# A Mamba block and a mixture of experts on one core: two batches of 1024 tokens, one after the other, become four chunks of 512 in one pipeline

### Which function is being tuned?

```python
# x: (2, 1024, 128); _layernorm(eps 1e-5); N = 2048 tokens, E = 8 experts, k = N / E = 256
x = x + _layernorm(_L0_attn_ref(_layernorm(x), ...))
x = x + _layernorm(_L0_ffn_ref(_layernorm(x), ...))

def mamba(xn, ...):                                  # D_INNER 256, D_STATE 16, D_CONV 4, DT_RANK 64
    x_in, z = split(einsum('btd,ed->bte', xn, in_proj_w))
    x_conv = silu(sum(conv_w[:, k] * x_pad[:, k:k + t, :] for k in range(4)) + conv_b)
    dt_low, B_ssm, C_ssm = split(einsum('bte,fe->btf', x_conv, x_proj_w))
    dt = softplus(einsum('btr,er->bte', dt_low, dt_proj_w) + dt_proj_b)
    A = -exp(A_log)
    def step(h, inp):                                # lax.scan over the tokens of a batch
        dt_t, B_t, C_t, u_t = inp                    # u is x_conv
        h = h * exp(dt_t[..., None] * A) + (dt_t * u_t)[..., None] * B_t[:, None, :]
        return h, einsum('bes,bs->be', h, C_t)
    y = (ys + x_conv * D) * silu(z)
    return einsum('bte,de->btd', y, out_proj_w)

def _L0_attn_ref(x, ...):
    x = x + mamba(rmsnorm(x), ...)
    return x + einsum(square(relu(einsum(rmsnorm(x), c_fc_w))), c_proj_w)

def _L0_ffn_ref(x, ...):                             # every expert takes its 256 likeliest tokens
    route_prob = softmax(xf @ Ws + bs).T
    route_vals, routes = top_k(route_prob, k)
    out = (gelu(xf[routes] @ W1 + b1) @ W2 + b2) * route_vals[..., None]
    return zeros((N, D)).at[routes.reshape(-1)].add(out.reshape(-1, D))
```

### What does the change do?

- The work runs in four chunks of 512 tokens (two per batch). Only the first chunk is projected before the scans; the projection, convolution and softplus of the following chunks and the output stages of the preceding ones are placed between the steps of a chunk, at fixed steps. There are 64 steps of half the length. The last state of each scan of a batch's first chunk is copied by ScalarE and starts the scan of its second chunk. The decays go to three rotating PSUM banks of 512, and the ring of input terms has 6 places instead of 4.
- GpSimd takes 40 products with C of 128x512 (9 of 16 steps, 13 in the last chunk) where it took 16 of 128x1024, and the softplus sums of chunks 1 to 3.
- The convolution becomes four accumulating matmuls, with input weights multiplied by the tap beforehand.
- The search compares 16-bit keys: five rounds on the upper 15 bits, five on the lower 15.
- The experts' rows are added to two arrays in DRAM, even and odd experts apart; the two are added on VectorE at the end.

```diff
-    RING = 4
+    RING = 6
+    BANKS = 3
+    AHEAD = 2
...
+    STEPS = NC * NS
+    POOLED = [k for k in range(STEPS) if 1 <= k % NS <= (9 if k < STEPS - NS else 13)]
+
+    bc_dram = nc.dram_tensor("bc_rows", (NC, 2, NS, CH), F32, kind="Internal").ap()
 
     ROW = DM + E
     xb_dram = nc.dram_tensor("ffn_in_rows", (N, ROW), F32, kind="Internal").ap()
-    fin_dram = nc.dram_tensor("ffn_sum_rows", (N, DM), F32, kind="Internal").ap()
+    SUMS = 2
+    fin_dram = [nc.dram_tensor(f"ffn_sum_rows{i}", (N, DM), F32, kind="Internal").ap() for i in range(SUMS)]
...
+        def state_bank(j):
+            return PS[:, 2 + j % BANKS, :]
+
+        YB, POST, PRE, WARM = 0, 5, 6, 1
+
+        def pooled_until(k):
+            return sum(1 for p in POOLED if p <= k)
...
+            def load_bc(k):
+                c, s = divmod(k, NS)
+                if s == 0:
+                    sp.wait_ge(s_bc_stored, 16 * (c + 1))
+                if k >= RING:
+                    sp.wait_ge(s_half_done, H * (k - RING + 1))
+                    if pooled_until(k - RING):
+                        sp.wait_ge(s_times_c_on_pool, pooled_until(k - RING))
+                sp.dma_start(BC[:, k % RING, :, :], bc_dram[c, :, s, :].unsqueeze(0).broadcast_to([P, 2, CH])
+                             ).then_inc(s_bc_slot_loaded[k % RING], 16)
...
+            def tail_difference(c):
+                pool.wait_ge(s_softplus_head, c + 1)
+                pool.wait_ge(s_softplus_log, c + 1)
+                pool.tensor_tensor(rest[:, :, :], log_part[:, :, :], rest[:, :, :], ALU.subtract).then_inc(s_tail_difference, 1)
+
+            def softplus(c):
+                pool.wait_ge(s_tail_bounded, c + 1)
+                pool.wait_ge(s_dt_taken, H * (c + 1))
+                pool.tensor_tensor(DT[:, c % 2, :, :], DT[:, c % 2, :, :], rest[:, :, :], ALU.add).then_inc(s_dt, 1)
+
+            def dt_u(c):
+                pool.wait_ge(s_dt, c + 1)
+                pool.tensor_tensor(DU[:, c % 2, :, :], DT[:, c % 2, :, :], XC[:, c % 2, :, :], ALU.mult).then_inc(s_dt_u, 1)
...
+            def input_term(k):
+                c, s = divmod(k, NS)
+                if s == 0:
+                    pool.wait_ge(s_dt_u, c + 1)
+                pool.wait_ge(s_bc_slot_loaded[k % RING], 16 * (k // RING + 1))
+                if k >= RING:
+                    pool.wait_ge(s_y_summed, k - RING + 1)
+                pool.tensor_tensor(DB[:, k % RING, :, :], DU[:, c % 2, :, :],
+                                   BC[:, k % RING, 0, :].unsqueeze(1).broadcast_to([P, H, CH]), ALU.mult
+                                   ).then_inc(s_input_term, 1)
 
             def second_half_times_c(k):
+                c, s = divmod(k, NS)
+                pool.wait_ge(s_half_done, H * k + 2)
+                if c % HC == 0:
+                    pool.wait_ge(s_carry, H * ((c // HC) * NS + s) + 2)
+                pool.tensor_tensor(DB[:, k % RING, 1, :], DB[:, k % RING, 1, :], BC[:, k % RING, 1, :], ALU.mult
+                                   ).then_inc(s_times_c_on_pool, 1)
...
+            for k in range(AHEAD):
+                input_term(k)
+            for k in range(STEPS):
+                c, s = divmod(k, NS)
+                if k - 1 in POOLED:
+                    second_half_times_c(k - 1)
+                if k + AHEAD < STEPS:
+                    input_term(k + AHEAD)
...
+                if c + 1 < NC:
+                    if s == 10:
+                        tail_difference(c + 1)
+                    if s == 12:
+                        softplus(c + 1)
+                    if s == 13:
+                        dt_u(c + 1)
+                elif s == 15:
+                    scale_and_shift(0, c - 1)
+            scale_and_shift(1, NC - 2)
+            rms_scales(NC - 1)
+            scale_and_shift(0, NC - 1)
+            scale_and_shift(1, NC - 1)
...
-                pool.wait_ge(s_scattered, CLEARED + e * 32)
+                pool.wait_ge(s_scattered[e % SUMS], CLEARED + (e // SUMS) * 32)
                 for j in range(SH):
                     pool.indirect_dma_start(
-                        out=fin_dram[:, :], out_offset=bass.IndirectOffsetOnAxis(ap=idx[:, e, j:j + 1], axis=0),
-                        in_=ost[e % 2][:, j, :], in_offset=None, compute_op=ALU.add).then_inc(s_scattered, 16)
+                        out=fin_dram[e % SUMS][:, :], out_offset=bass.IndirectOffsetOnAxis(ap=idx[:, e, j:j + 1], axis=0),
+                        in_=ost[e % 2][:, j, :], in_offset=None, compute_op=ALU.add).then_inc(s_scattered[e % SUMS], 16)
...
+            def silus(c):
+                act.wait_ge(s_conv_taken, H * (c + 1))
+                act.activation(XC[:, c % 2, :, :], XC[:, c % 2, :, :], ACT.Silu).then_inc(s_x_conv, 1)
+                act.wait_ge(s_z_taken, H * c)
+                act.activation(SZ[:, c % 3, :, :], SZ[:, c % 3, :, :], ACT.Silu).then_inc(s_gate_silu, 1)
...
+            def decay(j):
+                k, h = divmod(j, H)
+                c, s = divmod(k, NS)
+                if j >= BANKS:
+                    act.wait_ge(s_half_done, j - BANKS + 1)
+                    old, old_h = divmod(j - BANKS, H)
+                    old_c, old_s = divmod(old, NS)
+                    if old_c % HC == 0:
+                        state = DB[:, old % RING, 1, :] if old in POOLED and old_h == 1 else state_bank(j - BANKS)
+                        act.copy(carry[:, old_h, old_s:old_s + 1], state[:, CH - 1:CH]).then_inc(s_carry, 1)
+                        act.wait_ge(s_carry, H * ((old_c // HC) * NS + old_s) + old_h + 1)
+                if s == 0:
+                    act.wait_ge(s_dt, c + 1)
+                act.activation(state_bank(j), DT[:, c % 2, h, :], ACT.Exp, scale=aneg[:, h, s:s + 1]).then_inc(s_decay, 1)
...
+            act.wait_ge(s_x_dbl, 1)
+            for k in range(STEPS):
+                c, s = divmod(k, NS)
+                for h in range(H):
+                    decay(H * k + h)
+                if c == 0:
+                    if s in (3, 5, 9, 11):
+                        ln1((3, 5, 9, 11).index(s))
+                if c + 1 < NC:
+                    if s == 1:
+                        silus(c + 1)
+                    if s == 4:
+                        take_x_dbl(c + 1)
+                    if s == 6:
+                        take_dt(c + 1, 0)
+                        take_dt(c + 1, 1)
+                    if s == 7:
+                        exponential(c + 1)
+                    if s == 8:
+                        logarithm(c + 1)
...
+                if c + 2 < NC:
+                    if s == 10:
+                        take_turned_x(c + 2)
+                    if s == 12:
+                        take_conv(c + 2, 0)
+                    if s == 13:
+                        take_conv(c + 2, 1)
+                    if s == 14:
+                        take_z(c + 2, 0)
+                    if s == 15:
+                        take_z(c + 2, 1)
+                if c == NC - 1 and s == 15:
+                    second_norm(c - 1)
...
+            def scan(j):
+                nonlocal states_kept
+                k, h = divmod(j, H)
+                c, s = divmod(k, NS)
+                bank, term = state_bank(j), DB[:, k % RING, h, :]
+                dve.wait_ge(s_decay, j + 1)
+                if h == 0:
+                    dve.wait_ge(s_input_term, k + 1)
+                first = 0.0
+                if c % HC:
+                    dve.wait_ge(s_carry, H * ((c // HC) * NS + s) + h + 1)
+                    first = carry[:, h, s:s + 1]
+                if k in POOLED and h == 1:
+                    dve.tensor_tensor_scan(term, bank, term, first, ALU.mult, ALU.add).then_inc(s_half_done, 1)
...
+            routing_constants()
+            for k in range(STEPS):
+                c, s = divmod(k, NS)
+                for h in range(H):
+                    scan(H * k + h)
+                if c + 1 < NC and s == 8:
+                    log_argument(c + 1)
+                if c + 1 < NC and s == 11:
+                    tail_bound(c + 1)
+                if c >= 1:
+                    if s == 0:
+                        gate(c - 1)
+                    if s == 3:
+                        residual(c - 1)
+                if c >= 2:
+                    if s == 1:
+                        second_stats(c - 2)
+                    if s == 5:
+                        third_stats(c - 2)
+                    if s == 11:
+                        take_logits(c - 2)
+                if c == NC - 1 and s == 14:
+                    second_stats(c - 1)
 
             c = NC - 1
-            dve.wait_ge(s_ln2_scales, 4)
+            gate(c)
...
+            prob_bits = LG[:, :, :].bitcast(I32).rearrange("p e t -> p t e")
+            dve.tensor_scalar(bits[:, 0, :, :], prob_bits, PART_BITS, None, ALU.logical_shift_right)
+            dve.tensor_scalar(bits[:, 1, :, :], prob_bits, PART_MAX, None, ALU.bitwise_and)
+            dve.drain()
```

(164 more changed lines are left out.)

904 lines of the change are left out of this document (370 added, 534 removed).

### What does the profiler show before the change?

How to read it: one execution, slowest core, us unless ns; L and a number is a source line. 1 busy time by engine, 2 the same in 40 slices (tenths; PEclk the granted TensorE clock), 3 DMA queues, 4 the chain that set the end, 5 groups by cost and what they waited for, 6 DMA issues and landing times.

```text
span 472.4 us, 3662 instructions
## 1 busy us (share of the span) xinstructions
PE 277.6 (59%) x982; PEld 140.6 (30%) x982; DVE 366.0 (77%) x527; ACT 165.4 (35%) x257; POOL 285.4 (60%) x168
## 2 busy tenths in 40 slices
PE   6687350775576566877767767883632327995000
PEld 2222120222222221322222224562522213985000
DVE  5998999999999999999999997478477781121106
ACT  1579730343343433233333353555400000542004
POOL 5806686689888898788898931427200004785524
PEclk9998775689988998898898898996655556999555
DMA  6212600245444444345555200001620001562234
GB/s 190 73 49 83 279 1 1 90 178 177 164 143 152 164 173 157 113 178 178 178 178 177 90 0 2 0 0 46 177 52 0 0 1 30 137 134 22 22 72 122
DMA packets 30137, 47.02 MB, mean 100 GB/s; under 512 B 4934, under 2 KB 20012, under 8 KB 30124
## 3 DMA queue, kind: packets, MB, share of 16 engines
q1 hardware_dynamic: 27004, 43.67, 27.7%
q0 software_dynamic: 3120, 3.21, 4.2%
HBM read 42.35 MB, written 4.52 MB: 99 GB/s over the span
## 4 chain that ended last, share of the span: by engine, by line
DVE 47%; issue 24%; POOL 10%; DMA 6%; PE 5%; ACT 3%; POOLq 3%; DVEq 2%; ACTq 0%
DVE PS L903 15%; DVE PS L910 8%; DMA ffn_sum_rows<-DB,idx 5%; DVE DB L908 4%; POOL ffn_sum_rows L537 3%; POOL DB L528 3%; DVE BC L1043 2%; POOLq L506 2%; DVE DB L905 2%; DVE DB L891 1%; DVE DT L894 1%; DVE DT L867 1%; PE PS L1214 1%; PE PS L1351 1%; DVE DB L849 1%
## 5 line engine op out<-in xcount | busy, mean ns | idle before, releaser
L1265 PE MATMUL PS<-DB,ident 128*128 128x512 f32 x256 | 137.8, 684 | 81.4 <-POOL DB L478 39.5
L489 POOL TENSOR_TENSOR DB<-DU,BC 128x2048 f32<-128x2048 f32 x32 | 146.3, 4573 | 16.8 <-DMA BC<-bc_rows 11.0
L1265 PEld LDWEIGHTS PS<-DB,ident 128*128 128x128 f32 x256 | 51.5, 213 | 166.6 <-POOL DB L478 51.9
L903 DVE TENSOR_TENSOR_SCAN PS<-PS,DB 128x1024 f32<-128x1024 f32 x32 | 73.0, 2282 | 1.3 <-ACT PS L659 1.3
L659 ACT ACTIVATE PS<-DT,aneg 128x1024 f32<-128x1024 f32 x32 | 35.8, 1118 | 81.9 <-DVE DB L905 81.9
L665 ACT ACTIVATE PS<-DT,aneg 128x1024 f32<-128x1024 f32 x32 | 35.7, 1115 | 50.5 <-DVE DB L912 37.5
L478 POOL TENSOR_TENSOR DB<-DB,BC 128x1024 f32<-128x1024 f32 x16 | 37.5, 2341 | 24.0 <-DVE DB L908 24.0
L528 POOL DMA_INDIRECT DB<-ffn_in_rows,idx x16 | 15.6, 972 | 56.5 <-DVE idx L1125 52.0
L905 DVE TENSOR_TENSOR DB<-PS,BC 128x1024 f32<-128x1024 f32 x32 | 39.2, 1224 | 1.1
L910 DVE TENSOR_TENSOR_SCAN PS<-PS,DB 128x1024 f32<-128x1024 f32 x16 | 36.6, 2287 | 0.0
L908 DVE TENSOR_TENSOR_SCAN DB<-PS,DB 128x1024 f32<-128x1024 f32 x16 | 36.5, 2278 | 0.0
(11 more groups left out here) (179 smaller groups left out, 474.5 us busy)
## 6 DMA issues: line engine op xcount, KB each, us to landing
BC<-bc_rows SPq DMA_DIRECT2D x32, 1024.0 KB, 5.1
DA<-in_L_ffn_W_dram SPq DMA_DIRECT2D x16, 256.0 KB, 4.3
X<-in_L_attn_x_dram SPq DMA_DIRECT2D x4, 256.0 KB, 4.1
ffn_in_rows<-DB SPq DMA_DIRECT2D x4, 256.0 KB, 2.4
DB<-ffn_sum_rows SPq DMA_DIRECT2D x4, 256.0 KB, 3.8
out_dram<-DB SPq DMA_DIRECT2D x4, 256.0 KB, 2.3
ffn_sum_rows<-zero POOLq DMA_DIRECT2D x2, 384.0 KB, 4.1
b2r<-in_L_ffn_b_dram SPq DMA_DIRECT2D x1, 512.0 KB
```

Source lines behind the costliest of these rows:

```text
L489: pool.tensor_tensor(DB[:, i, :, :], DU[:, b, :, :], BC[:, i, 0, :].unsqueeze(1).broadcast_to([P, H, T]), ALU.mult).then_inc(s_input_term, 1)
L903: dve.tensor_tensor_scan(states[0], states[0], DB[:, i, 0, :], 0.0, ALU.mult, ALU.add).then_inc(s_states_first_half, 1)
L1265: last = pe.matmul(PS[:, 2 * hc + h, :], ident[:, :], DB[:, i, h, hc * CH:(hc + 1) * CH], start=False, stop=False, skip_group_check=True)
```

### What were the times without the change?

| | |
|---|---|
| time, median of 3 (lowest to highest) | 475.38 us (473.79 to 475.45) |
| the profiled execution: its time, its span | 474.12 us, 472.4 us |
| VectorE (DVE) busy | 366.0 us, 77% of the span |
| GpSimd (POOL) busy | 285.4 us, 60% |
| TensorE (PE) busy | 277.6 us, 59% |
| ScalarE (ACT) busy | 165.4 us, 35% |
| chain that ended last | DVE 47%, issue 24%, POOL 10%, DMA 6%, PE 5% |

### What was expected?

VectorE, never idle, was taken to bound the scans, with latency ruling before and after. 475 - 36 (head) + 49 (scans) - 23 (tail) - 6 (search) - 6 (experts and sum) = 453 us, 8 times in 10 between 438 and 470.

### What happened to the run time?

New time over old: 1.0565, so slower.

The changed kernel takes 500.77 us (median of 4 runs, 499.93 to 504.65) against 475.36 us before: ratio 1.0565, 95% interval 1.0503 to 1.0628. It is 25 us slower where 22 us less was forecast. (The medians alone give a ratio of 1.053; the profiled execution of the changed kernel, 504.65 us, was the slowest of the four.)

A forecast was written before the change was run, and what follows sets the result against it.

The forecast's parts named there:

- with 12 us of stalls: Scan stage: stalls between VectorE and GpSimd and from ScalarE's table loads add 12 us; scans take 256 us instead of 207.
- The work terms: Scan stage: VectorE 244 us (scans 152, products 60, other chunks' work 32); GpSimd 232 us, nearly as full.
- GpSimd and VectorE hindering each other: Scan stage: steps take 4.4 us instead of 4.0, scans 280 us, kernel 477; chance of a slower kernel 0.10.
- ScalarE's table loads: Between the scans: named as one source of the 12 us of stalls, with no size of their own.
- Head: Before the first scan: only one chunk of four is projected first, so scans begin at 45 us instead of 81, 36 less.
- Tail: Last chunk after the scans: its chain of matmuls and norms alone takes about 30 us instead of 53, 23 less.
- Search, experts and end: After the tail: search 6 us less; experts 9 us less, with 3 given back for the second load and the sum.
- The experts' term: Experts' adds: 28 us of waiting for the add before go, but GpSimd's issue of transfers sets the pace; 9 us less.

### Why was the prediction wrong?

The prediction said 453 us, from less time before the scans, in the tail, the search and the experts against 49 us more in the scans. The kernel took 501. By the profiled executions the scans took 91 us more, and this stage makes 42 us of the miss.

**Main cause.** Between the first scan and the last gate VectorE stood idle for 51.4 of 298.3 us, where it had been busy for 204.5 of 207.5 before the change. The wait begins on TensorE: in each step it computed the step's sums of states first, which wait for the products with C (42 us for GpSimd's, 35 us for VectorE's own), and other chunks' products behind them. ScalarE, in program order, stood 74 us at those products, and the decays of the next steps stood behind them. With the other chunks' products put ahead of the step's sums, and nothing else changed, the kernel took 468.9 us instead of 500.8, faster than before the change (475.4), and VectorE's listed waits fell to 20.4 us, although TensorE still waited 43 us for GpSimd's products. TensorE's granted clock rose with it, from 0.83 to 0.90; what that is worth of the 32 us was not measured apart. In the profile the engines keep to their program's order: in chunk 1 ScalarE stood 4.76 us at one product of TensorE and 2.17 us at the next, made the decays of the next step only then, at 182.47 us, and VectorE waited 4.45 us for them. The Trainium skill, "PSUM — Partial Sum Buffer", section "Engine vs sequencer instructions", says that the queues of ScalarE, VectorE and GpSimd are strictly first in, first out, and that matmuls start and complete in program order; this trace agrees, by the place just told.

**The step that failed: "with 12 us of stalls".** The prediction put VectorE's stalls between the scans at 12 us. They measured 51 us, and some 5 more lie in gaps too short to be listed as waits. The prediction compared the busy sums of VectorE (244 us) and GpSimd (232 us) and added a small sum for coupling. Busy sums cannot show a wait that runs through one in-order queue after another: a product with C of GpSimd or VectorE, TensorE's sum, TensorE's product for another chunk, ScalarE's copy of it, ScalarE's next decay, VectorE's scan. Only three banks of decays, one and a half steps, stand between the last two; that a longer stop of ScalarE reaches VectorE is argued from this, and more banks were not tried. Not every stall took this way: the longest wait for a decay, 4.51 us, stood behind factors of a norm that ScalarE awaited from GpSimd itself.

**The work terms held.** VectorE's work between the scans was forecast at 244 us and measured 241.5: 128 scans of 1.21 to 1.28 us (means; 159.7 us), 88 products of 0.69 us (60.9 us), and 20.9 us for gates, residuals, statistics and softplus. That the sum fits so well is partly luck: the scans cost 8 us more than the 152 forecast, the rest 11 us less than the 32. GpSimd's 232 us were 225.7, with its products with C at 1.29 us each where 1.15 was forecast and the softplus and norm work about 10 us under its 40. The added work, 37 us on VectorE, is a loss that is not from queues: with both the other chunks' products moved ahead of the sums and 18 products with C taken off GpSimd, VectorE waited only 7.4 us, and the stage still took 260.7 us, 53 more than before the change. The pipeline pays that for the stages before and behind the scans.

**The rival of the prediction, GpSimd and VectorE hindering each other.** It named 4.4 us per step and 477 us in all; the step measured 4.66 us. Part of it is right: with 22 instead of 40 products on GpSimd the kernel took 483.1 us. But with TensorE's queue put in order first, the same edit gained 4 us (468.9 to 465.0), so that GpSimd's effect and that of the order overlap: GpSimd mattered in good part as the engine that TensorE's sums waited for. By itself it counted for less: behind the reordered queue the edit still took 13 us off VectorE's waits and put 10 us of work on it. ScalarE's table loads, which the prediction also named, were not the cause: with these loads left out between the scans the kernel took 499.5 us.

**Head, forecast 36 us less, measured 31.** The first scan was held by small constants for the routing, made on VectorE from 40.5 to 50.4 us beside GpSimd's first input terms. They were not in the prediction. Moved behind the last gate, the scans began at 41.7 us, yet the kernel took 497.8 us, only 3 us less.

**Tail, forecast 23 us less, measured 14.** The chain of one chunk from its gate to the first threshold was put at 30 us by judgement and took 39.

**Search, experts and end** were right in direction, and within 4 us in size: 9 us less in search and indices where 6 were forecast (a comparison fell from 904 to 388 ns), 9 less in the experts' adds, 2.5 more for the second load and the sum. The experts' term came out right although VectorE's wait for the adds, put at 28 us and said to go, only fell to 22: that wait was not what the stage's length hung on. On the chain that ended last, the transfers of the adds fell from 23 to 12 us in this stage and GpSimd's issue of them rose from 14 to 20, so that the issue, as forecast, has the larger share of the pace.

### What carries over to other kernels?

When work of one chunk is placed between the steps of another, sum up busy times for the bound, but follow the loop through each in-order queue for the stalls: what does this engine stand at, what stands behind it, and how many steps of buffer lie between. In the queue of the engine that serves both, put the products that another engine will wait for ahead of the sums that wait for somebody themselves; here that edit alone was worth 32 us. Look also at what small setup work runs beside: here five small instructions took 6.8 us beside GpSimd's input terms and 0.8 us elsewhere, though moving them gave only 3 us of the kernel's time.

### What did the runs show of the hardware?

- Small VectorE instructions beside GpSimd: the five that make the 16-bit search constants (128x8) took 166 to 171 ns each with GpSimd idle, and a median of 2209 ns (one of them 159 ns) beside its input terms of about 2.3 us. In the changed kernel's head:

```profile
40.80 6.80 DVE L981 TENSOR_SCALAR jbits<-jrow 128x8 int16<-128x8 int32 x5
```

- The softplus bound (two inputs of 128x1024 in SBUF) took 1.23 us with GpSimd idle and 3.35 us beside it, and the input term that GpSimd began while it ran also took 3.35 us instead of 2.35:

```profile
97.33 3.35 DVE L886 SCALAR_TENSOR_TENSOR rest<-rest,DU 128x1024 f32<-128x1024 f32 x1 [1.50 <-POOL rest L488]
99.55 3.35 POOL L506 TENSOR_TENSOR DB<-DU,BC 128x1024 f32<-128x1024 f32 x1
```

The Trainium skill, "SBUF — State Buffer", section "Who interferes with whom", calls the pair of SBUF ports that VectorE and GpSimd share an exclusive lock: a VectorE instruction with two SBUF inputs contends with a GpSimd instruction that reads SBUF, and in VectorE's two-port modes whoever issues first holds the pair for the whole instruction. The times agree with turns of whole instructions: the bound began at 97.33 us, beside an input term that had begun at 97.25, and 3.35 us is about the rest of that term and its own 1.23; the next term, begun at 99.55, lasted for the rest of the bound (to 100.68) and then 2.2 us. The scans, which read one operand from PSUM, kept 1.21 to 1.28 us beside GpSimd.

- A scan that starts from a column of carried states took 1.28 us against 1.22 us from zero: 64 times 0.06, 4 us in all.
- TensorE's granted clock was 0.83 of 2.4 GHz on average over the changed kernel's scans, where TensorE's sums waited 42 us for GpSimd and 35 us for VectorE, and 0.90 with other chunks' products moved ahead of the sums, where they waited 43 and 23 us; a matmul of the sums took 742 ns on average in the one and 670 ns in the other. How much of the 32 us comes from the clock was not measured apart. In step 12 of chunk 1 of the changed kernel, behind idle times of TensorE of 1.45 and 0.80 us at its sums, the granted clock was 0.53 (near 1.2 GHz, the lower of its two levels) from 174.9 to 178.2 us. The two matmuls of a product of the two-layer block took 1.60 us there, and 1.02 us at the full clock in the same step with the products moved.
